# Cross-attention and expert FFN: inverse roots of eight tiles' variances on VectorE instead of ScalarE

**Trace summary.** The page is one execution under the profiler, slowest core; times in us unless marked ns, Lnnn a source line. Parts: engine busy times, 40 slices in busy tenths (PEclk is TensorE's granted clock), DMA queues, the critical chain, the costliest instruction groups (busy, mean ns, idle before and its releaser), DMA issues.

```text
span 756.8 us, 14867 instructions
## 1 busy us (share of the span) xinstructions
PE 739.0 (98%) x6074; PEld 397.1 (52%) x6074; DVE 591.2 (78%) x789; ACT 538.0 (71%) x1000; POOL 83.6 (11%) x111
## 2 busy tenths in 40 slices
PE   5999999999999999999999999999999998999998
PEld 4754444444444444444444444444444444779988
DVE  2758889999999999999999999999997136754341
ACT  3612278888898888988888888888889865383450
POOL 5421214100000021000002100000210000062000
PEclk9999999999999999999999999999999999999999
DMA  9888780000101010010101001010100000030011
GB/s 234 212 164 227 192 299 10 23 23 8 31 2 32 22 40 23 8 31 2 32 23 39 25 6 31 2 32 2 39 6 4 10 1 9 14 105 1 29 36 49
DMA packets 23907, 39.30 MB, mean 52 GB/s; under 512 B 4731, under 2 KB 13764, under 8 KB 23840
## 3 DMA queue, kind: packets, MB, share of 16 engines
q1 hardware_dynamic: 21022, 33.97, 17.0%
q0 software_dynamic: 1792, 4.18, 1.9%
q10 hardware_dynamic: 1026, 0.21, 0.2%
HBM read 22.27 MB, written 13.50 MB: 47 GB/s over the span
## 4 chain that ended last, share of the span: by engine, by line
PE 93%; DVE 3%; DMA 2%; ACT 1%; issue 0%; SPq 0%; DVEq 0%; ACTq 0%
PE ps L1231 29%; PE ps L1211 22%; PE ps L1193 17%; PE ps L1303 3%; PE ps L1168 2%; PE ps L1268 2%; PE ps L1422 2%; PE ps L1420 2%; PE ps L1421 2%; PE ps L1400 2%; PE ps L1401 2%; PE ps L1405 2%; PE ps L1151 2%; PE ps L1157 1%; PE ps L1127 1%; DVE part_max L953 1%
## 5 line engine op out<-in xcount | busy, mean ns | idle before, releaser
L953 DVE TENSOR_REDUCE part_max<-ps 128x2 f32<-128x804 f32 x512 | 482.9, 990 | 38.2 <-PE ps L1193 30.5
L806 ACT ACTIVATE r_p<-ps 128x512 f32<-128x512 f32 (+1 forms) x832 | 441.7, 596 | 83.7 <-PE ps L1211 66.5
L1231 PE MATMUL ps<-r_p,v_all 128*32 128x256 f32 (+2 forms) x3200 | 252.8, 399 | 0.7 <-ACT r_c L786 0.3
L1211 PE MATMUL ps<-r_kq 50*128 50x512 f32 (+1 forms) x832 | 229.0, 458 | 1.7 <-ACT r_p L806 1.6
L1193 PE MATMUL ps<-r_kq 48*128 48x402 f32 x1024 | 217.9, 397 | 0.8 <-DVE part_max L953 0.8
L1211 PEld LDWEIGHTS ps<-r_kq 50*128 50x128 f32 (+1 forms) x832 | 107.4, 180 | 118.9 <-ACT r_p L806 91.2
L1193 PEld LDWEIGHTS ps<-r_kq 48*128 48x128 f32 x1024 | 99.5, 184 | 81.8 <-issue 44.7
L1231 PEld LDWEIGHTS ps<-r_p,v_all 128*32 128x32 f32 (+1 forms) x3200 | 68.0, 108 | 102.1 <-issue 66.0
L1095 DVE TENSOR_TENSOR hid<-r_c,hid 128x512 fp32r<-128x512 f32 x32 | 24.7, 780 | 35.9 <-ACT hid L852 35.7
L865 ACT ACTIVATE r_c<-ps,b_sb 128x512 f32<-128x512 f32 x32 | 21.9, 687 | 27.2 <-PE ps L1405 24.6
L1422 PE MATMUL ps<-w_high,hid 128*128 128x256 f32 x128 | 36.0, 281 | 0.0
(11 more groups left out here) (117 smaller groups left out, 467.2 us busy)
## 6 DMA issues: line engine op xcount, KB each, us to landing
r_kq<-q_terms SPq DMA_DIRECT2D x32, 192.0 KB, 3.6
r_kq<-k_terms SPq DMA_DIRECT2D x8, 600.4 KB
q_terms<-q_part SPq DMA_DIRECT2D x8, 512.0 KB, 4.5
k_terms<-k_part SPq DMA_DIRECT2D x4, 800.5 KB, 11.0
xs<-in_x SPq DMA_DIRECT2D x4, 512.0 KB, 12.0
q_terms<-q_part SPq DMA_DIRECT2D x8, 256.0 KB, 4.6
xs<-in_x POOLq DMA_DIRECT2D x1, 2048.0 KB, 12.2
out_x<-xs SPq DMA_DIRECT2D x16, 128.0 KB, 1.7
```

Of the source, the lines that this page charges most:

```text
L806: act.activation(probs[0:rows, s % PR, j, :], ps[0:rows, e % NE, :], ACT.Exp, scale=SCALE).then_inc(prob_s, 1)
L953: dve.reduce_max(part_max[:, unit % 2, :, j, t, quarter], ps[:, bank:bank + 2, 0:MW], AX.X).then_inc(max_s, 1)
L1211: pe.matmul(ps[0:rows, e % NE, :], kpack[half, pair, kt * P:kt * P + rows], qbuf[half, pair, :], start=True, stop=True).then_inc(score_s, 1)
L1231: last = pe.matmul(ps[j * COL:(j + 1) * COL, V_BANK, cols], v, probs[0:rows, s % PR, j, cols], start=(kt == 0), stop=(kt == KT - 1 and par ...
```

**Timings so far.**

- median of 3: 755.71 us (755.56 to 760.7)
- profiled execution, time: 758.89 us
- profiled execution, span: 756.8 us
- mean granted TensorE clock: 0.998
- PE busy: 739.0 us (98%)
- DVE busy: 591.2 us (78%)
- ACT busy: 538.0 us (71%)
- chain that ended last: PE 93%, DVE 3%, DMA 2%, ACT 1%

**Task.**

```python
def _layernorm(x, axis=-1, eps=1e-05):
    m = jnp.mean(x, axis=axis, keepdims=True)
    v = jnp.var(x, axis=axis, keepdims=True)
    return (x - m) / jnp.sqrt(v + eps)
# x: 1 x 2048 x 256, ctx: 1 x 1601 x 256; 16 heads of 16; float32
x = x + xattn(_layernorm(x), ctx)     # softmax(q k^T / 4) v, then wo and bo
x = x + ffn(_layernorm(x))            # one of 8 experts, chosen by the mean token; 256 -> 1024 -> 256
```

**Modification.** The square root for tiles 0 to 7 is no longer taken by ScalarE. VectorE computes their inverse roots itself: it makes a first guess from the bits of var + eps with a shift and a subtraction from a constant, and refines it in four Newton steps, y <- y (1.5 - 0.5 a y y). `link` lets each instruction raise a semaphore and waits for it before the next one. The roots of tiles 8 to 15 are made as before.

```diff
+    i32 = mybir.dt.int32
+    NEWTON = 4
+    FIRST_TILES = (NC - 2) * TQ
+        newton = sb("newton", [P, 4, FIRST_TILES])
-        ROOT_AT = NC * SLOTS - 3
...
-                if s == ROOT_AT:
-                    root(0, FIRST_ROOT)
...
-            def normalise(t0, t1):
-
-                link(dve.reciprocal(rstd[:, t0:t1], sd[:, t0:t1]))
+            def inverse_root(t0, t1):
+
+                n = t1 - t0
+                a, h, y, z = (newton[:, i, 0:n] for i in range(4))
+                bits = [x.bitcast(i32) for x in (a, y)]
+                link(dve.tensor_scalar(a, mv[:, t0:t1, 1], EPS, 1.0, ALU.add, ALU.mult))
+                link(dve.tensor_scalar(bits[1], bits[0], 1, None, ALU.logical_shift_right))
+                link(dve.tensor_scalar(bits[1], bits[1], -1, 0x5F3759DF, ALU.mult, ALU.add))
+                link(dve.tensor_scalar(h, a, -0.5, 0.0, ALU.mult, ALU.add))
+                for i in range(NEWTON):
+                    out = y if i < NEWTON - 1 else rstd[:, t0:t1]
+                    link(dve.tensor_tensor(z, y, y, ALU.mult))
+                    link(dve.tensor_tensor(z, z, h, ALU.mult))
+                    link(dve.scalar_tensor_tensor(out, z, 1.5, y, ALU.add, ALU.mult))
+
+            def normalise(t0, t1, by_root=True):
+
+                if by_root:
+                    link(dve.reciprocal(rstd[:, t0:t1], sd[:, t0:t1]))
+                else:
+                    inverse_root(t0, t1)
                 for t in range(t0, t1):
                     dve.tensor_scalar(xn2[:, t, :], xs[:, t, :], mv[:, t, 0:1], rstd[:, t:t + 1],
                                       ALU.subtract, ALU.mult).then_inc(xn2_s, 1)
...
-                    dve.wait_ge(sqrt_s, 3)
-                    normalise(0, FIRST_ROOT)
+                    normalise(0, FIRST_ROOT, by_root=False)
...
-                    dve.wait_ge(sqrt_s, 4)
+                    dve.wait_ge(sqrt_s, 3)
...
-            dve.wait_ge(sqrt_s, 5)
+            dve.wait_ge(sqrt_s, 4)
```

**Outcome.** New time over old: 1.003, so close to no change.

The changed kernel is 0.30% slower: ratio to the kernel before 1.003, 95% interval 1.0016 to 1.0043, which is 2.3 us (1.2 to 3.3). On the 755.71 us of before that is 758.0 us (756.9 to 759.0), just above the forecast range, which ended at 757.6. (In that comparison, 22 executions of each kernel, the medians were 759.9 and 758.16 us; nine executions of the changed kernel took 760.4 to 764.2 us, of the kernel before two took over 760.4.) The profiled execution spans 758.0 us, before 756.8, and its mean granted clock is 0.995, before 0.998.

What follows compares the result with a forecast made beforehand. TensorE (98% busy) was taken to bound the kernel. 3.5 us saved against 2.8 us of added steps, then low clock costing up to 1.6 us: 0.5 us later with it, 0.7 earlier without; predicted 755.8 us, range 753.9 to 757.6.

Steps and rivals of the forecast that it cites:

- The removed stall, with the half clock behind it, is worth 3.5 us.: Last attention unit: without ScalarE's root, 1.64 us idle plus half of 3.3 us low clock go; twelfth projection ends 3.5 us earlier.
- 16 linked steps at 0.19 us, less the reciprocal: 2.8 us added.: VectorE, between last tile's statistics and normalisation: 16 steps at 0.19 us make 3.0, less 0.24 for the reciprocal, 2.8 us added.
- Normalisation starts 0.7 us earlier.: VectorE's normalisation behind the twelfth projection was to start 0.7 us earlier than 633.63, and the turn too.
- TensorE waits 3.6 us for the turn, and the clock probably falls.: Between twelfth projection and turn: TensorE's wait grows from 0.8 us by 2.8 to 3.6, probably followed by the low clock.
- the two cases: Kernel's end: 0.5 us later with the low clock over the turn, 0.7 us earlier without it.
- The low clock lasts 3.3 us and costs at most 1.6 us, a little of it hidden, so the kernel ends 0.5 us later.: Over the turn: about 3.3 us at half rate cost up to 1.6 us, a little hidden; the kernel ends 0.5 us later.
- The way to a clearly slower time: VectorE's steps cost 0.25 us each and low clock reaches the last 32 value matmuls: 758.3 us; slower by over 1%, chance 0.01.

**Why the prediction was wrong.**

The main cause: the change takes a stall worth 3.4 us out of the last attention unit, and puts 3.0 us of VectorE's small steps just ahead of the point where TensorE needs their result, for the turn (the transposes of the normalised tiles). TensorE then stands idle for 3.76 us, and its granted clock is at 0.50 (1.2 GHz) for 6.8 us, 5.8 of them while it makes the turn and the last products with v. That low clock costs 2.1 us: with 13 extra matmuls put into the wait and nothing else altered, the clock stayed at 1.00 and the stage, here and below the stretch from VectorE's addition of the eighth projection to the router, took 38.59 us instead of 40.73 (39.11 before the change). The kernel came out 0.30% (0.16 to 0.43%) slower, 2.3 us, where 755.8 us, as good as no change, was forecast with a range up to 757.6.

Point by point:

- *The removed stall, with the half clock behind it, is worth 3.5 us.* Right. Up to the twelfth projection's statistics 3.40 us were saved. ScalarE's table load, root and second table load had stopped TensorE for 1.64 us, and its clock was at half for 3.4 us behind that. With ScalarE's root put back beside the new steps, the stage took 3.57 us more.
- *16 linked steps at 0.19 us, less the reciprocal: 2.8 us added.* Nearly right: 0.20 us from one to the next (0.17 busy, where 0.15 was taken), 2.96 us added. The Trainium skill, page "VectorE: DVE Perf Modes", section "The TRN2 errata", gives (N+151)/0.96 ns for an fp32 tensor_tensor, checked there at 512 and 2048 elements. Worked out for 8 elements that is an estimate of 166 ns; the trace agrees, with 0.17 us a step.
- *Normalisation starts 0.7 us earlier.* It starts 0.74 us earlier by the two traces' own times, but these are already 0.30 apart at the eighth projection; within the stage it is 0.44 (3.40 - 2.96).
- *TensorE waits 3.6 us for the turn, and the clock probably falls.* Right: 3.76 us, and the clock fell. The forecast of 755.8 us lay between the two cases, 0.5 us later with the low clock and 0.7 us earlier without; with the low clock alone it would have been 756.2.
- *The low clock lasts 3.3 us and costs at most 1.6 us, a little of it hidden, so the kernel ends 0.5 us later.* This is the step that failed, in its size. The length was copied from one trace of the kernel before, where 1.64 us of idle was followed by 3.4 us. Here it was 6.8 us, of which 1.0 fell into the wait and 5.8 on work. TensorE took 2.62 us longer for that work, and a wait of 0.66 us for ScalarE behind it went away, so that 2.1 us were left: the turn's first blocks cost 1.60 us more and the rest 0.46. The forecast had 1.2 us left. With two of the four refinements left out the wait was 2.58 us and the low clock 3.4 us again, worth 1.05 us; with a clock cost smaller by so much the changed kernel's stage would have been 0.6 us longer than before, near the 0.5 that was forecast for this case.
- *The way to a clearly slower time: the low clock lasts into the last 32 value matmuls, and steps of 0.25 us.* The first half came true: those matmuls took 2.96 us instead of 1.94. The second did not (0.20 us), so that the 758.3 us named for both lie close to the measured 758.0 in part by luck. The idle was more than twice as long as the one that the length was read from, a reason to give the longer low clock more weight.

The stage accounts for +1.62 us, which alone would have given 757.3 us, inside the range; the interval of the times, 1.2 to 3.3 us, holds it. The 0.7 us between that and the middle of the measured times stay open. Nine of the changed kernel's 22 executions took 760.4 to 764.2 us, of the kernel before two of 22 took over 760.4; most of the nine had a mean clock of 0.996, no lower than the 0.995 of the shorter ones, and no trace shows one of them. Among the 12 executions with the extra matmuls there was none of these (756.2 to 758.2 us), so they may belong to the long wait, which is not shown.

The loss does not lie in VectorE doing the roots as such. The same 16 steps, moved forward to where the eight tiles' statistics are complete, made the kernel 0.55% (0.41 to 0.69%) faster than before, 4.2 us: VectorE's queue had gaps of over 2 us there, TensorE waited 0.54 us for the turn, and the clock stayed at 1.00.

**What to carry to other kernels.**

Work that replaces a stall should stand where its inputs are ready, not where its result is wanted: with the same instructions in one place the kernel was 4.2 us faster than before, in the other 2.3 us slower. When a change makes TensorE wait longer, add to the wait the work behind it at half rate, and do not take the length of the low clock from a shorter wait or from one trace. A few throwaway matmuls in the wait tell how much of a loss is clock.

**What the runs showed of the hardware.**

- In the profiled executions the granted clock stayed at 1.00 behind waits of 0.52, 0.54 and 0.81 us; it was at 0.50 for 3.4 us behind 1.64 and 2.58 us, and for 6.8 us behind 3.76 and 3.80 us. In the longest two the fall came while TensorE was still idle, 1.0 and 0.9 us before the turn began.
- The low clock differed between executions of one kernel. A low clock of 3.4 us goes with a mean of 0.998 in the traces, one of 6.8 us with 0.995. Of 23 executions of the kernel before, 16 had 0.998 (median 757.96 us) and five had 1.0 (756.96), so that behind the same stall the clock did not always fall. Of 22 of the changed kernel, 18 had 0.995 or 0.996, three 0.998 and one 0.993.
- In the changed kernel the clock was still at 0.50 at 636.8, although TensorE had been at work again since 634.41; it rose at 640.2, after 5.8 us of work without a gap.
- Two changes of ScalarE's table and a root of 8 elements took 2.91 us (622.96 to 625.87), each load 1.28 us. The Trainium skill, page "ScalarE: Activation LUTs", section "What ACT_TABLE_LOAD costs", has about 1283 ns for the load, with which the trace agrees, and 2.66 us for a whole switch with its drain. Two such switches come to an estimated 5.3 us by that page, but this trace shows 2.91 for both and the root, and the measurement decides.
